# The middle part of a selective scan: the state as weights, C as the stream, and B laid out in groups of four steps

## The chip, the core and the metric

The kernel runs on one core of a Trainium2 chip. The metric is the device time of one launch in microseconds. The engines are PE (TensorE, matmuls; its weight loads are shown apart as PEld), DVE (VectorE), ACT (ScalarE), POOL (GpSimd) and SP (SyncE, which here issues the transfers). TensorE's clock has two levels, 1.2 and 2.4 GHz; the profile gives the granted one as a share, 0.50 or 1.00.

## What is computed

Four layers run one behind the other on 8 sequences of 1024 steps with 128 channels: a state-space layer, two layers of windowed attention, a selective scan and a layer of experts. The change is in the scan, which for each sequence is this (`x` after normalisation, projection and convolution is `xc`, 256 channels; 16 states for a channel):

```python
dt = soft_clamp(softplus(xc @ W_dt.T + b_dt), 0.001, 0.1, 0.5)
Bp, Cp = xc @ W_B.T, xc @ W_C.T
dA = exp(soft_clamp(dt[..., None] * A, -8.0, 8.0, 0.5))
dB = dt[..., None] * Bp[:, :, None, :]
def step(h, inp):
    dA_t, dB_t, x_t, C_t, t = inp
    h = h * dA_t + dB_t * x_t[:, :, None]
    nrm = sqrt(sum(h * h, axis=(1, 2), keepdims=True))
    fac = minimum(20.0 / (nrm + 1e-08), 1.0)
    h = where(t % 10 == 0, h * fac, h)
    y = einsum('bdn,bn->bd', h, C_t) + D_param * x_t
    return (h, y)
x_out = x_ssm * (gate * sigmoid(gate)) @ W_out.T
```

## The kernel before

The scan layer is three functions. `scan_front` (L1355) makes, sequence by sequence, dt, the product of dt and x split into three bf16 parts (`part`), B split likewise (`b_three`), C, the gate and the skip term, and stores all but C to HBM. C stays in SBUF in `c_all`. `scan_core` (L1841) runs the recurrence, and `scan_end` (L2174) multiplies y by the gate and projects it.

`scan_core` goes through time in 104 segments of `SEG` = 10 steps, since the norm of the state is needed every tenth step. Its 16 streams (8 sequences, two halves of 128 channels each) form two groups `g` of 8, so there are 208 half-steps. The 128 partitions of a group are 8 streams by 16 states, and along the row lie 128 channels by `PITCH` = 11 cells of fp32: one for the carry and ten for the steps. Two steps of one channel are neighbours, and two channels of one step lie 44 B apart. In every half-step

- POOL multiplies dt by A in two halves (L2002), makes the padded block of C in `cz` (L2009), and the inverse norm (L2029);
- ACT makes the decay with tanh and exp (L2049, L2051), squares the state (L2069), takes the norm over (L2081) and moves y out of PSUM (`move_y`, L2059);
- PE makes the input u of the scan (L2104), 10 steps in 3 pieces of 47, 46 and 35 columns because of the banks of PSUM, by 72 rows (8 streams by 9 parts); its weights are the 128 columns (stream, state) of one step from `spread`, in which 40 steps are the innermost dimension, so that two weights lie 80 B apart. It makes the outputs (L2113), 10 fp32 matmuls of two passes each, with 80 columns of `cz` as weights (10 steps by 8 streams, those of the other steps zero) and the 128 channels of the state as the stream, and the norm (L2124);
- DVE sets the carry (L2160) and runs the scan (L2168).

PE's order is fixed by the code: outputs of one group, norm, u of the other group. The loop has 13 turns (`TURNS`) of 8 segments (`BODY`), the first unrolled. SP loads dt for two segments and a group (1280 KB, L1923), `part` (360 KB, L1928) and for four segments `spread` in 8 pieces (L1934), and stores y (L1939), each behind the waits ahead of it in the order of the code. Loads run up to two tiles ahead, and `dt`, `part` and B are padded behind the last segment, so that the last turn can load as well; the end of `scan_core` waits for these loads too. At the start SP issues the two dt loads (L1923), three constants (L1944), the `part` loads and the spread loads.

In `scan_front` SP stores B by L1501 in runs of 80 B, and the zero tiles behind the last step by L1464 to L1467. DVE clears these tiles first (L1709 to L1711). SP's waits at L1486 and L1510 are those for the low part of `part` and for the skip term. In `scan_end` L2287 are the transposes of y, L2299 the matmuls of the projection. The two rows of the fourth layer are from its router, L2540.

## Time and profile before

| | us |
|---|---|
| median of 3 runs | 5543.72 |
| lowest and highest | 5540.65, 5547.10 |
| the profiled execution | 5562.51 |
| its span | 5560.7 |
| `scan_front`, `scan_core`, `scan_end` in it, about | 3242–3565, 3565–5041, 5041–5172 |
| PE busy in the span | 4508.7 (81%) |
| DVE, ACT, POOL busy | 3368.8, 2513.4, 2226.5 |

The profile is of one execution, 18.8 us longer than the median. Matmuls are pipelined, and the ends that the profile gives them are modelled: the time that one takes is read from the start of one to the start of the next. A row of a timeline with xcount gathers instructions of one line that follow each other, and its first number is the start of the first. "PEclk" is the mean granted clock in a window, "DMA" the mean busy share of the 16 DMA engines.

### The profile page before, as it was taken

The numbers are of one execution on the slowest core, as the hardware profiler recorded it, in microseconds if no ns is written. First come the engines' busy times: TensorE is split into PE (matmuls) and PEld (weight loads), VectorE is DVE, ScalarE is ACT, GpSimd is POOL, SyncE is SP. The second block draws the span as 40 slices with busy tenths as digits, with TensorE's granted clock in tenths as the row PEclk, the third lists the DMA queues.
The fourth block names the chain that finished last, engine by engine and source line by source line (L and its number), as shares of the span: only waits on it lengthen the run. The fifth ranks groups of instructions, "written<-read, shape, count | busy, mean of one in ns | idle before, by whom it ended". The sixth has DMA issues, their size and how long they took to land. (4 is left out here: it accounts for less than half of the span.)

```text
span 5560.7 us, 89085 instructions
## 1 busy us (share of the span) xinstructions
PE 4508.7 (81%) x30428; PEld 3453.0 (62%) x30428; DVE 3368.8 (61%) x6908; ACT 2513.4 (45%) x5012; POOL 2226.5 (40%) x1951
## 2 busy tenths in 40 slices
PE   7888847777787777878877869499999999996687
PEld 4555526665565555556655635288888888885455
DVE  4455565656666666656566658455555555553688
ACT  3443434445554444444445536444444544441222
POOL 2434342333434343323343313255555555551233
PEclk8888868999998999998888989788898888887888
DMA  0000010000000000000000035555555555558100
GB/s 22 8 15 8 11 48 3 11 3 3 11 2 11 2 11 3 11 3 11 3 3 7 2 103 166 146 153 131 136 134 136 142 140 128 133 135 285 39 23 23
DMA packets 256712, 328.28 MB, mean 59 GB/s; under 512 B 88467, under 2 KB 228542, under 8 KB 237983
## 3 DMA queue, kind: packets, MB, share of 16 engines
q1 hardware_dynamic: 256351, 323.10, 21.9%
q8 instruction: 271, 4.44, 0.3%
q14 instruction: 90, 0.74, 0.0%
HBM read 248.16 MB, written 69.66 MB: 57 GB/s over the span
## 5 line engine op out<-in xcount | busy, mean ns | idle before, releaser
L2113 PE MATMUL c_y<-c_state,c_cz 128*80 128x128 f32 x4160 | 983.0, 406 | 14.3 <-POOL c_cz L2009 9.2
L2113 PEld LDWEIGHTS c_y<-c_state,c_cz 128*80 128x80 f32 x4160 | 765.8, 190 | 151.4 <-issue 12.8
L2002 POOL TENSOR_TENSOR c_dta<-c_dtr,c_a_t 128x640 f32<-128x640 f32 x424 | 663.0, 1565 | 54.1 <-DMA c_dtr<-scan_dt 27.2
L2168 DVE TENSOR_TENSOR_SCAN c_state<-c_decay,c_u 128x1408 f32<-128x1408 f32 x208 | 642.0, 3086 | 8.2
L2104 PE MATMUL c_u<-c_par,c_spread 72*128 72x47 bf16 (+2 forms) x6240 | 419.3, 237 | 66.0 <-DMA c_spread<-scan_b_parts 66.0
L976 PE MATMUL b_bank<-b_w_qkv,b_hT 128*128 x768 | 435.7, 717 | 41.5 <-issue 28.3
L2104 PEld LDWEIGHTS c_u<-c_par,c_spread 72*128 72x128 bf16 x6240 | 419.4, 168 | 66.2 <-issue 66.2
L837 POOL TENSOR_TENSOR b_rstd<-b_var,b_minus_half 128x4 f32<-128x4 f32 x32 | 32.2, 1006 | 1069.2 <-DVE b_var L1136 1069.2
L911 ACT ACTIVATE b_probs<-b_shifted_s 128x512 f32<-128x512 f32 x256 | 161.3, 630 | 542.7 <-DVE b_shifted_s L1226 542.7
L966 PE MATMUL b_bank<-b_ident,b_rot 128*128 128x128 f32 x1024 | 170.5, 321 | 283.0 <-DVE b_rot L1200 283.0
L832 POOL TENSOR_TENSOR b_inv<-b_ss,b_minus_half 128x16 f32<-128x16 f32 x128 | 371.1, 2899 | 0.1
L966 PEld LDWEIGHTS b_bank<-b_ident,b_rot 128*128 128x128 f32 x1024 | 136.5, 165 | 367.8 <-issue 349.9
L2059 ACT ACTIVATE c_ys<-c_y 80x128 f32<-80x128 f32 x208 | 56.8, 273 | 670.8 <-PE c_y L2113 654.7
L2029 POOL TENSOR_TENSOR c_over<-c_norm,c_minus_half 128x1 f32<-128x1 f32 x206 | 111.3, 540 | 568.2 <-ACT c_norm L2081 568.2
L1225 DVE TENSOR_REDUCE b_row_max<-b_bank 128x4 f32<-128x512 f32 x256 | 177.1, 692 | 250.6 <-PE b_bank L1000 179.1
L2157 DVE TENSOR_SCALAR c_fac<-c_over 128x1 f32<-128x1 f32 x206 | 31.7, 154 | 481.6 <-POOL c_over L2029 481.6
L976 PEld LDWEIGHTS b_bank<-b_w_qkv,b_hT 128*128 128x128 f32 x768 | 171.8, 238 | 240.2 <-issue 240.2
L825 POOL TENSOR_TENSOR b_rot_cos<-b_shifted_s,b_tab_now 128x512 f32<-128x512 f32 x128 | 179.8, 1405 | 335.2 <-ACT b_shifted_s L884 335.2
L1200 DVE TENSOR_TENSOR b_rot<-b_rot_sin,b_inv 128x1024 f32<-128x1024 f32 x128 | 264.2, 2064 | 48.3 <-issue 24.7
L2049 ACT ACTIVATE c_decay<-c_dta 128x1280 f32<-128x1280 f32 x210 | 270.1, 1286 | 16.5 <-POOL c_dta L2002 16.5
L2051 ACT ACTIVATE c_decay<-c_decay 128x1280 f32<-128x1280 f32 x210 | 267.8, 1275 | 6.7
L1207 DVE TENSOR_REDUCE b_ss<-b_square 128x16 f32<-128x1024 f32 x128 | 156.2, 1220 | 134.5 <-ACT b_square L883 123.8
(345 smaller groups left out, 10480.3 us busy)
## 6 DMA issues: line engine op xcount, KB each, us to landing
c_dtr<-scan_dt SPq DMA_DIRECT2D x110, 1280.0 KB
c_par<-scan_part SPq DMA_DIRECT2D x108, 360.0 KB
scan_part<-c_part SPq DMA_DIRECT2D x48, 256.0 KB, 4.2
scan_y<-c_ys SPq DMA_DIRECT2D x104, 80.0 KB, 16.3
scan_gate<-c_sg SPq DMA_DIRECT2D x8, 1024.0 KB, 6.7
scan_skip<-c_skip SPq DMA_DIRECT2D x8, 1024.0 KB, 3.9
scan_dt<-c_dt SPq DMA_DIRECT2D x16, 512.0 KB, 5.1
c_yr<-scan_y SPq DMA_DIRECT2D x8, 1024.0 KB, 8.1
```

The lines of the kernel that those rows point to most:

```text
L825: pool.tensor_tensor(rot_cos[:, c % 2, 1], k, wide(tab_now[:, 2, c], 1, [P, H, HD]), ALU.mult)
L832: inv_ready.mark(pool.tensor_tensor(inv[:, c % 2].rearrange("p a h -> p (a h)"), ss[:, c % 2].rearrange("p a h -> p (a h)"), minus_half[:] ...
L966: ins = pe.transpose(bank[6 + a][:, j * P:(j + 1) * P], rot[:, c % 2, a, 2 * j:2 * j + 2].rearrange("p h e -> p (h e)"), ident[:])
L976: ins = pe.matmul(bank[3 * (c % 2) + j][:], hT[:, c * P:(c + 1) * P], w_qkv[:, bass.ds(depth, 1), j].squeeze(1), start=True, stop=True)
L1200: rot_ready.mark(dve.tensor_tensor(rot[:, c % 2].rearrange("p a h e -> p (a h) e"), rot_sin[:, c % 2].rearrange("p a h e -> p (a h) e"), w ...
L1225: own(dve.tensor_reduce(row_max[:, u % 2], of, AX_X, ALU.max))
L2002: return pool.tensor_tensor(dta[g][k][:, d:d + 64].rearrange("p d t -> p t d"), dtr[g][m_k][:, at:at + SEG, d:d + 64], wide(a_t[:, d:d + 6 ...
L2049: act.activation(cells, dta[g][k][:], ACT.Tanh).then_inc(th_ready[g], 1)
L2051: act.activation(cells, cells, ACT.Exp, scale=16.0).then_inc(decay_ready[g], 1)
L2104: ins = pe.matmul(u[g][:, PITCH * lo + cell:PITCH * (hi - 1) + cell + 1:PITCH], spread[g][k][:, :, :, (j % 4) * SEG + t].rearrange("r x n ...
L2113: ins = pe.matmul(yb[g][0:OUT, 0:P], cz[g][j % 2][:, t * OUT:(t + 1) * OUT], state[g][j % 2][:, :, t], start=(t == 0), stop=(t == SEG - 1))
L2168: dve.tensor_tensor_scan(state[g][j % 2][:].rearrange("p d t -> p (d t)"), decay[g][j % 2][:].rearrange("p d t -> p (d t)"), u[g][:, 0:PIT ...
```

## The change

The outputs (now L2131) take the 128 channels of the state as weights and stream the 80 columns of `cz`. So the sums come out with the channels on the partitions, y is gathered in `ys` for four segments, stored with time innermost in runs of 160 B (1024 of them in a store, 52 stores instead of 104), and loaded by `scan_end` as it is used there; the transposes and the multiplications from PSUM become one multiplication for each sequence.

B is stored in groups of four steps (`b_quads`), in three copies: three stores of 16x260x4 elements, runs of 8 B, and two copies from HBM to HBM, for which SP waits for the stores (`b_stored`). These stand ahead of the stores of `part` of the same sequence. In `spread` the weights of one step lie 8 B apart. A spread load is of 9 rows by 10 pieces of 128 B.

The last turn is unrolled as well and leaves out what lies past the last segment, on SP the loads and on POOL and ACT the products and decays; `TAU` is 1040 steps instead of 1100, and the zero tiles are 1152 elements long instead of 8576. The constants are loaded first, and then dt, part and spread group by group. The memsets of `cz` go from DVE to POOL.

```diff
@@ -1344,15 +1344,15 @@
 ROWS = 2 * GRP * TERMS
 PAIR = 2 * SEG
 CHUNK = 4 * SEG
-TAU = 55 * PAIR
-CHUNKS = 28
 SIG = SEG * SEGS
-LEAD = 2
+TAU = SIG
+QUADS = TAU // 4
+LEAD = CHUNK
...
-        zero = sb("zero", [2 * B, (TAU - L - PAD) * P])
-        zero_b = sb("zero_b", [6 * B, (TAU - L - PAD) * P], BF16)
+        zero = sb("zero", [2 * B, PAD * P])
...
@@ -1481,6 +1482,10 @@
             for n in range(B + 2):
                 if n >= 2:
                     m = n - 2
+                    sp.wait_ge(b_stored, 48 * (m + 1))
+                    for j in (1, 2):
+                        sp.dma_start(b_quads[m // GRP, m % GRP, j].rearrange("i q n t -> i (q n t)"),
+                                     b_quads[m // GRP, m % GRP, 0].rearrange("i q n t -> i (q n t)")).then_inc(b_copied, 16)
                     sp.wait_ge(high_ready, m + 1)
...
                     for i in range(3):
-                        sp.dma_start(b_parts[g, :, r, i].rearrange("c n t -> n c t"),
-                                     b_three[:, i].rearrange("n (c t) -> n c t", t=CHUNK)).then_inc(b_stored, 16)
+                        sp.dma_start(b_quads[g, r, 0, i].rearrange("q n t -> n q t"),
+                                     b_three[:, i].rearrange("n (q t) -> n q t", t=4)).then_inc(b_stored, 16)
...
+        spread = [[sb(f"spread{g}{k}", [ROWS, CHUNK // 4, X, NS, 4], BF16) for k in range(2)] for g in range(2)]
...
+        ys = [[sb(f"ys{g}{k}", [P, X, CHUNK]) for k in range(2)] for g in range(2)]
...
             body(0)
-            with eng.Fori(1, TURNS) as it:
+            with eng.Fori(1, TURNS - 1) as it:
                 body(it)
+            body(TURNS - 1)
...
+        def last(it):
+
+            return isinstance(it, int) and it == TURNS - 1
...
             def load_spread(g, n, k):
                 for x in range(X):
-                    sp.dma_start(spread[g][k][TERMS * x:TERMS * (x + 1), x].rearrange("r n t -> r (n t)"),
-                                 b_parts[g, bass.ds(n, 1), x // 2].squeeze(0).rearrange("i n t -> i (n t)").unsqueeze(0).to_broadcast(
-                                     [3, 3, NS * CHUNK])).then_inc(spread_in_k[g][k], 16)
-
-            def store(g, m, k):
-                sp.dma_start(y_out[g, bass.ds(LEAD + 2 * m, 2)].rearrange("s r d -> r s d"), ys[g][k][:]).then_inc(y_stored[g][k], 16)
-
-            for g in range(2):
-                load_dt(g, 0, 0)
+                    sp.dma_start(spread[g][k][TERMS * x:TERMS * (x + 1), :, x].rearrange("r q n t -> r q (n t)"),
+                                 b_quads[g, x // 2, :, :, bass.ds(n * (CHUNK // 4), CHUNK // 4)].rearrange("j i q n t -> (j i) q (n t)")).then_inc(spread_in_k[g][k], 16)
+
+            def store(g, n, k):
+                sp.dma_start(y_out[g, :, :, bass.ds(LEAD + n * CHUNK, CHUNK)].rearrange("x d t -> d x t"), ys[g][k][:]).then_inc(y_stored[g][k], 16)
+
             for to, of in loads:
                 sp.dma_start(to[:], of).then_inc(loaded_w, 16)
             for g in range(2):
+                load_dt(g, 0, 0)
                 load_par(g, 0, 0)
-            for g in range(2):
                 sp.wait_ge(zeroed, 1 + g)
                 load_spread(g, 0, 0)
             for g in range(2):
@@ -1962,29 +1969,32 @@
                     for g in range(2):
                         if j % 2 == 1:
                             m = (j + 3) // 2
+                            if not (last(it) and m + 1 > 3):
+                                sp.wait_ge(zeroed, 3)
+                                sp.wait_ge(dta_ready[g], it * BODY + (j + 3))
+                                load_dt(g, it * (BODY // 2) + m + 1, (m + 1) % 2)
+                            if not (last(it) and m > 3):
+                                sp.wait_ge(zeroed, 3)
+                                sp.wait_ge(mm_u[g], it * BODY + (j + 1))
+                                load_par(g, it * (BODY // 2) + m, m % 2)
+                        if j % 4 == 3 and not last(it):
+                            load_spread(g, it * 2 + (2 + j // 4), (j // 4) % 2)
+                        if j == 1 and past(it):
                             sp.wait_ge(zeroed, 3)
-                            sp.wait_ge(dta_ready[g], it * BODY + (j + 3))
-                            load_dt(g, it * (BODY // 2) + m + 1, (m + 1) % 2)
+                            sp.wait_ge(y_moved[g], it * BODY)
+                            store(g, it * 2 - 1, 1)
+                        if j == 5:
                             sp.wait_ge(zeroed, 3)
-                            sp.wait_ge(mm_u[g], it * BODY + (j + 1))
-                            load_par(g, it * (BODY // 2) + m, m % 2)
-                        if j % 4 == 3:
-                            load_spread(g, it * 2 + (2 + j // 4), (j // 4) % 2)
-                        if j >= 3 and j % 2 == 1 or j == 1 and past(it):
-                            sp.wait_ge(zeroed, 3)
-                            sp.wait_ge(y_moved[g], it * BODY + (j - 1))
-                            store(g, it * (BODY // 2) + (j - 3) // 2, ((j - 3) // 2) % 2)
+                            sp.wait_ge(y_moved[g], it * BODY + 4)
+                            store(g, it * 2, 0)
 
...
                 sp.wait_ge(y_moved[g], SEGS)
-                store(g, SEGS // 2 - 1, 1)
+                store(g, 2 * TURNS - 1, 1)
             for g in range(2):
                 for k in range(2):
-                    sp.wait_ge(y_stored[g][k], 16 * 2 * TURNS)
-                    sp.wait_ge(dt_in_k[g][k], 16 * (2 * TURNS + 1 + (1 - k)))
-                    sp.wait_ge(par_in_k[g][k], 16 * (2 * TURNS + 1))
-                    sp.wait_ge(spread_in_k[g][k], 128 * (TURNS + 1))
+                    sp.wait_ge(y_stored[g][k], 16 * TURNS)
...
             pool.wait_ge(pool_own, 6)
+            for g in range(2):
+                for k in range(2):
+                    pool.memset(cz[g][k][:], 0.0).then_inc(pool_own, 1)
+            pool.wait_ge(pool_own, 10)
             pool.wait_ge(a_ready, 3)
...
+                k = (j // 4) % 2
+                if j % 4 == 0 and past(it):
+                    act.wait_ge(y_stored[g][k], it * 16)
+                at = (j % 4) * SEG
+                act.activation(ys[g][k][:, :, at:at + SEG], yb[g][:, 0:OUT].rearrange("p (t x) -> p x t", t=SEG), ACT.Copy).then_inc(y_moved[g], 1)
...
-                                        spread[g][k][:, :, :, (j % 4) * SEG + t].rearrange("r x n -> r (x n)"),
+                                        spread[g][k][:, ((j % 4) * SEG + t) // 4, :, :, ((j % 4) * SEG + t) % 4].rearrange("r x n -> r (x n)"),
                                         par[g][m % 2][:, at + t, lo:hi], start=True, stop=True)
...
-                    ins = pe.matmul(yb[g][0:OUT, 0:P], cz[g][j % 2][:, t * OUT:(t + 1) * OUT], state[g][j % 2][:, :, t],
+                    ins = pe.matmul(yb[g][:, 0:OUT], state[g][j % 2][:, :, t], cz[g][j % 2][:, t * OUT:(t + 1) * OUT],
                                     start=(t == 0), stop=(t == SEG - 1))
...
         def _(dve):
-            for k in range(2):
-                for g in range(2):
-                    dve.memset(cz[g][k][:], 0.0)
-                    ins = dve.memset(spread[g][k][:], 0.0)
-                    if k == 0 or g == 1:
-                        ins.then_inc(zeroed, 1)
+            for g in range(2):
+                dve.memset(spread[g][0][:], 0.0).then_inc(zeroed, 1)
             dve.wait_ge(a_ready, 2)
             dve.tensor_scalar(a_t[:], a_t[:], -0.5 / (8.0 + 1e-8), None, ALU.mult).then_inc(a_ready, 1)
+            dve.memset(spread[0][1][:], 0.0)
+            dve.memset(spread[1][1][:], 0.0).then_inc(zeroed, 1)
...
-        bank = [ctx.enter_context(nc.psum_tensor(f"c2_bank{n}", [P, 512], F32)) for n in range(8)]
-        ident = sb("ident", [P, P])
+        bank = [ctx.enter_context(nc.psum_tensor(f"c2_bank{n}", [P, 512], F32)) for n in range(4)]
...
                 k = n % DEPTH
-                r = n % GRP
-                of = y_in[n // GRP].rearrange("s (t x) d -> (s t) (x d)", t=SEG)
-                sp.dma_start(yr[:, k], of[FROM:FROM + L, 2 * r * P:2 * (r + 1) * P].rearrange("(c p) e -> p c e", p=P)).then_inc(y_loaded[k], 16)
+                x = 2 * (n % GRP)
+                sp.dma_start(y[:, k], y_in[n // GRP, x:x + 2, :, FROM:FROM + L].rearrange("h d t -> d h t")).then_inc(y_loaded[k], 16)
...
-            sp.dma_start(ident[:], const["ident"]).then_inc(loaded_w, 16)
+            load(0)
+            sp.dma_start(w_out[:], w["W_outT"]).then_inc(loaded_w, 16)
             sp.dma_start(res[:], w["residual_scale"].partition_broadcast(P)).then_inc(loaded_w, 16)
-            sp.dma_start(w_out[:], w["W_outT"]).then_inc(loaded_w, 16)
-            for n in range(DEPTH):
+            for n in range(1, DEPTH):
...
             def out(n):
                 pe.wait_ge(g_loaded[n % DEPTH], 32 * (n // DEPTH + 1))
+                pe.wait_ge(yg_ready, n + 1)
                 for g in range(2):
-                    pe.wait_ge(yg_ready, 4 * n + 2 * g + 2)
                     if n >= 2:
                         pe.wait_ge(os_ready, 2 * (n - 2) + g + 1)
                     for c in range(4 * g, 4 * g + 4):
                         for i in range(2 * K):
                             of = yg[:, n % 2, i % K] if i < K else skip[:, n % DEPTH, i % K]
-                            ins = pe.matmul(bank[4 + 2 * (n % 2) + g][:, (c % 4) * D:(c % 4 + 1) * D], of[:, c * P:(c + 1) * P],
+                            ins = pe.matmul(bank[2 * (n % 2) + g][:, (c % 4) * D:(c % 4 + 1) * D], of[:, c * P:(c + 1) * P],
...
-                if n + 1 < B:
-                    turned(n + 1)
                 out(n)
...
-                for g in range(2):
-                    for q in range(K):
-                        at = slice(512 * g, 512 * (g + 1))
-                        dve.wait_ge(t_y, 4 * n + 2 * g + q + 1)
-                        dve.tensor_tensor(yg[:, n % 2, q, at], bank[2 * g + q][:], sg[:, n % DEPTH, q, at], ALU.mult).then_inc(yg_ready, 1)
+                dve.wait_ge(y_loaded[n % DEPTH], 16 * (n // DEPTH + 1))
+                dve.tensor_tensor(yg[:, n % 2], y[:, n % DEPTH], sg[:, n % DEPTH], ALU.mult).then_inc(yg_ready, 1)
 
             gate(0)
+            dve.wait_ge(res_ready, 1)
+            dve.tensor_scalar(res[:], res[:], 0.5, None, ALU.mult).then_inc(res_ready, 1)
+            dve.wait_ge(res_ready, 2)
...
-    y = scratch("scan_y", [2, LEAD + SEGS, SEG * 2 * GRP, P])
+    y = scratch("scan_y", [2, 2 * GRP, P, LEAD + SIG])
     dt = scratch("scan_dt", [2, GRP, 2, TAU, P])
     part = nc.dram_tensor("scan_part", [2, GRP, 2, 3, TAU, P], BF16, kind="Internal").ap()
-    b_parts = nc.dram_tensor("scan_b_parts", [2, CHUNKS, GRP, 3, NS, CHUNK], BF16, kind="Internal").ap()
+    b_quads = nc.dram_tensor("scan_b_quads", [2, GRP, 3, 3, QUADS, NS, 4], BF16, kind="Internal").ap()
```

On PE in the steady part, the end of u of group 1, the outputs of group 1, the norm of group 0 and the beginning of its u (numbers behind a name are group and buffer). Before:

```order
L2104 MATMUL c1_u1<-c1_par10,c1_spread10 128x35
L2113 MATMUL c1_y1<-c1_state10,c1_cz10 80x128 x10
L2124 MATMUL c1_y0<-c1_ssq0,c1_alike 128x1
L2104 MATMUL c1_u0<-c1_par01,c1_spread00 128x47
L2104 MATMUL c1_u0<-c1_par01,c1_spread00 128x46
L2104 MATMUL c1_u0<-c1_par01,c1_spread00 128x35
```

and after:

```order
L2122 MATMUL c1_u1<-c1_par10,c1_spread10 128x35
L2131 MATMUL c1_y1<-c1_cz10,c1_state10 128x80 x10
L2142 MATMUL c1_y0<-c1_ssq0,c1_alike 128x1
L2122 MATMUL c1_u0<-c1_par01,c1_spread00 128x47
L2122 MATMUL c1_u0<-c1_par01,c1_spread00 128x46
L2122 MATMUL c1_u0<-c1_par01,c1_spread00 128x35
```

The order is the same; in the outputs weights and stream have changed places, 80x128 to 128x80.

On SP at the start of `scan_core` (a_t, alike and own_col are the constants). Before:

```order
L1923 DMA c_dtr<-scan_dt 128x1x2560 x2
L1944 DMA c_a_t<-in_scan_A_logT 128x1x128
L1944 DMA c_alike<-in_const_scan_alike 128x128
L1944 DMA c_own_col<-in_const_scan_own 128x8
L1928 DMA c_par<-scan_part 72x1x2560 x2
L1934 DMA c_spread<-scan_b_parts 9x1x640 x16
L1923 DMA c_dtr<-scan_dt 128x1x2560
```

and after:

```order
L1951 DMA c_a_t<-in_scan_A_logT 128x1x128
L1951 DMA c_alike<-in_const_scan_alike 128x128
L1951 DMA c_own_col<-in_const_scan_own 128x8
L1933 DMA c_dtr<-scan_dt 128x1x2560
L1938 DMA c_par<-scan_part 72x1x2560
L1944 DMA c_spread<-scan_b_quads 9x10x64 x8
L1933 DMA c_dtr<-scan_dt 128x1x2560
L1938 DMA c_par<-scan_part 72x1x2560
L1944 DMA c_spread<-scan_b_quads 9x10x64 x8
L1933 DMA c_dtr<-scan_dt 128x1x2560
```

The constants have moved ahead of the dt loads, and the spread loads of group 0 ahead of the dt and part loads of group 1.

On SP in `scan_front`, one sequence in the middle. Before:

```order
L1498 DMA c_c_all<-c_bc 16x1024 x2
L1501 DMA scan_b_parts<-c_b_three 16x28x40 x3
L1505 DMA scan_dt<-c_dt 128x8x128 x2
L1508 DMA scan_gate<-c_sg 128x2048
L1510 DMA scan_skip<-c_skip 128x2048
L1489 DMA scan_part<-c_part 128x8x128 x6
L1475 DMA scan_base<-c_xn 128x8x128
```

and after:

```order
L1503 DMA c_c_all<-c_bc 16x1024 x2
L1506 DMA scan_b_quads<-c_b_three 16x260x4 x3
L1510 DMA scan_dt<-c_dt 128x8x128 x2
L1513 DMA scan_gate<-c_sg 128x2048
L1515 DMA scan_skip<-c_skip 128x2048
L1487 DMA scan_b_quads<-scan_b_quads 16x3120 x2
L1494 DMA scan_part<-c_part 128x8x128 x6
L1476 DMA scan_base<-c_xn 128x8x128
```

The stores of B have more and shorter runs, and two copies stand ahead of the six part stores.

## Rows read from the trace of the kernel before

**Rows 1.** Windows: us, then busy per engine, PEclk, DMA share, GB/s.

```profile
3225.00:3565.00 340.00, 252.66 (x864) 139.66 (x862) 235.61 (x420) 182.40 (x285) 99.23 (x59) 0.89 0.54 152
3600.00:5017.00 1417.00, 1366.59 (x10769) 1211.62 (x10767) 766.26 (x621) 687.31 (x1243) 809.28 (x834) 0.86 0.54 137
5041.00:5180.00 139.00, 83.54 (x640) 81.84 (x640) 51.45 (x161) 26.96 (x66) 32.22 (x18) 0.79 0.88 286
3650.00:3685.00 35.00, 32.02 (x240) 29.32 (x240) 22.10 (x18) 14.96 (x30) 24.63 (x26) 0.76 0.55 184
```

**Rows 2.** Waits of 3600 to 5017: total us, times, longest.

```profile
ACT c_ys L2059 <- PE c_y L2113: 650.4, 201, 4.8
...
POOL c_dta L2002 <- DMA c_dtr<-scan_dt: 27.2, 4, 9.1
```

**Rows 3.** Timeline of TensorE around 4205: start, us, instruction.

```profile
4202.58 2.04 PE L2104 MATMUL c_u<-c_par,c_spread 72*128 72x47 bf16 x30
4204.45 4.72 PE L2113 MATMUL c_y<-c_state,c_cz 128*80 128x128 f32 x20
4208.99 0.37 PE L2124 MATMUL c_y<-c_ssq,c_alike 128*128 128x1 f32 x2
4209.22 2.00 PE L2104 MATMUL c_u<-c_par,c_spread 72*128 72x47 bf16 x30
```

**Rows 4.** Timeline of TensorE around 4685.

```profile
4684.52 2.31 PE L2104 MATMUL c_u<-c_par,c_spread 72*128 72x47 bf16 x30
4686.64 4.10 PE L2113 MATMUL c_y<-c_state,c_cz 128*80 128x128 f32 x17
```

**Rows 5.** Windows around these half-steps and one of layer four.

```profile
4202.40:4205.70 3.30, 3.30 (x39) 3.03 (x39) 1.16 (x3) 3.03 (x5) 2.56 (x4) 1.00 0.49 126
4205.80:4209.10 3.30, 3.30 (x17) 3.28 (x16) 2.43 (x1) 0.15 (x2) 1.21 (x1) 0.50 0.60 129
4682.60:4687.00 4.40, 2.92 (x34) 2.93 (x35) 0.29 (x2) 2.27 (x3) 1.97 (x2) 0.50 0.53 149
5231.90:5233.80 1.90, 1.88 (x17) 1.88 (x17) 1.75 (x5) 0.00 (x0) 0.00 (x0) 1.00 0.00 0
```

**Rows 6.** Timeline of TensorE, the router of the fourth layer.

```profile
5231.93 1.95 PE L2540 MATMUL d_bank<-d_router,d_xnT 128*128 128x8 f32 x16 [0.74 <-ACT d_xnT L2510]
5233.73 2.49 PE L2547 MATMUL d_bank<-d_xnT,d_w 128*128 128x512 f32 x5
```

**Rows 7.** Timeline of TensorE, output projection of the third layer.

```profile
5066.53 0.61 PE L2299 MATMUL c_bank<-c_w_out,c_yg 128*128 128x128 f32 x4
5066.97 0.61 PE L2299 MATMUL c_bank<-c_w_out,c_skip 128*128 128x128 f32 x4
```

**Rows 8.** Timeline of SyncE (SPq: DMA issues), end of the middle part.

```profile
5024.51 3.71 SPq L1939 DMA_DIRECT2D scan_y<-c_ys  x3
5041.41 0.36 SPq L2238 DMA_DIRECT2D c_ident<-in_const_ident  x1
```

**Rows 9.** Timeline of ScalarE there, the last move of y.

```profile
5017.48 0.27 ACT L2059 ACTIVATE c_ys<-c_y 80x128 f32<-80x128 f32 x1 [4.26 <-PE c_y L2113]
```

**Rows 10.** The page, part 6: median us from issue to landing.

```profile
scan_part<-c_part SPq DMA_DIRECT2D x48, 256.0 KB, 4.2
```

**Rows 11.** Timeline of SyncE, start of the middle part.

```profile
3578.11 17.57 SPq L1934 DMA_DIRECT2D c_spread<-scan_b_parts  x16
```

**Rows 12.** Timeline of TensorE there, the first matmuls.

```profile
3596.77 4.46 PE L2104 MATMUL c_u<-c_par,c_spread 72*128 72x47 bf16 x60 [65.98 <-DMA c_spread<-scan_b_parts]
```

**Rows 13.** Timeline of VectorE, start of the front part.

```profile
3244.64 7.21 DVE L1709 MEMSET c_zero<- 16x8576 f32 x1 [6.27 <-issue]
```

**Rows 14.** Timeline of SyncE, the shift in the attention layer.

```profile
882.22 6.52 SPq L784 DMA_DIRECT2D b_rot_cos<-b_xr  x1
```

**Rows 15.** Waits of SyncE from 3242 to 3565.

```profile
SPq L1510 <- DVE c_skip L1795: 70.4, 8, 12.3
SPq L1486 <- DVE c_part L1780: 66.9, 8, 11.5
```

59 lines of the change are left out of this document (22 added, 37 removed).

## The prediction

> **What bounds the kernel now.** I read the stages by window first, then the groups and waits of the longest stage, then single half-steps. The scan's middle part, 3600 to 5017 us, is a quarter of the span, and in it TensorE is busy 1366.59 of 1417 us, while POOL has 809, DVE 766 and ScalarE 687 [rows 1]. Divided by its 208 half-steps (104 segments, two groups) this is 6.81 us each, of which POOL fills 3.89, DVE 3.68 and ScalarE 3.30. The waits agree: ScalarE waits 650.4 us for the outputs of TensorE, and POOL only 27.2 us for a transfer, in 4 waits [rows 2]. A half-step is 30 bf16 matmuls for u, 10 fp32 matmuls in two passes, 20, for the outputs, and a small norm. One of them has u from 4202.58 to 4204.45, 1.87 us or 62 ns each, the outputs to 4208.99, 4.54 us or 227 ns a pass, and norm to 4209.22, 0.23 us: 6.64 us in all [rows 3]. What the change does to those 62 and 227 ns is nearly the whole forecast; transfers, end, start and front are small terms.
>
> **What sets the 62 and the 227 ns.** That u ran at the granted clock of 1.00 (2.4 GHz); at 0.50 (1.2 GHz) another takes 2.12 us (4684.52 to 4686.64), 71 ns each [rows 3 to 5]. A block bound by cycles would halve from the one level to the other, so at 1.2 GHz the 71 ns may be cycles and at 2.4 GHz the 62 are something else; the cycles alone would be at most 36 ns there. The outputs of the same half-step ran mostly at 0.50 [rows 5], and still in step at 227 ns, although contiguous passes cost half that at 1.00: 128 weights with 8 streamed columns take 1.80 us for 16, 112 ns [rows 5, 6], and 128 streamed columns against 128 contiguous weights 0.44 us for 4, 110 ns [rows 7]. What differs is the step in SBUF: the state is read at 44 B, and 227/128 is 1.77 ns per element. The spread weights of u are read at 80 B; 62 ns for 128 weights is what four parallel reads of 32 elements at 1.9 ns would give. So I take strided reads as the bound of both, and independent of the clock.
>
> The Trainium skill ("SBUF — State Buffer", the section "Door 1: The DMA port swizzle") says that SBUF has lines of 16 bytes, that two hits in a line are needed for full bandwidth, and that a step of up to four fp32 or eight bf16 elements is free. By that rule weights 8 B apart are free and state elements 44 B apart are not, whichever side of the matmul reads them. The rows above agree on the 44 and the 80 B; no row here shows 8 B. By the rule the sum is the one below; if 8 B weren't free, it would be that of the second rival.
>
> **The change, part by part.** The sum is made against the profiled run, 5562.5 us, which is 18.8 above the median of 5543.7.
>
> u: its weights come to lie 8 B apart. Bounds: nothing gained (62 ns) and the cycles alone (36 ns, or 1.07 us for 30). I take 38 ns, 1.15 us, nearest the cycles, because one line would then hold two elements. Gain 0.72 us in a half-step, 0 where the clock is low. I take 198 of 208 half-steps as having u at the full clock, since with a mean of 0.86 the low stretches that I looked at lie mostly over outputs, as the one in rows 5: 143 us.
>
> Outputs: the state becomes the weights (128, at 44 B) and C streams (80 contiguous). Bounds: 112 ns a pass, as contiguous weights do [rows 6], and 227 plus 80 streamed columns not hidden, 80 × 110/128 = 69, so 296 ns. I take 227, since the strided read is only moved from one port to the other, and loads lie beside streaming in rows 7. Gain 0. The half-step becomes 0.2 + 1.15 + 4.54 = 5.9 us, still over POOL's 3.89.
>
> Transfers: each half-step is now shorter with the same dt and part bytes. The DMA share is 0.54 at 137 GB/s [rows 1], or 0.93 MB a half-step; in 5.9 us that is 158 GB/s, and 1024 runs of 160 B a store and 128-B pieces in spread add runs. Other stretches of this kernel carried 184 GB/s at 0.55 and 286 GB/s at 0.88 [rows 1]. Bounds 0 and 0.1 us in every half-step, +21 us; I take +14. Queued behind a late dt load on SP are the part, spread and store issues; POOL's products would wait for it.
>
> End of the core: part and spread loads stand on SP ahead of the last y stores, which are issued at 5024.51, though the last outputs are moved by 5017.75; the next stage begins at 5041.41, 23.7 us later [rows 8, 9]. The unrolled last turn leaves loads past the end out. What stays is a store and its landing: 13 us at most, as here behind loads (from 5028.2), and 4.2 us as the part stores land in the front [rows 10]. I take a stretch of 9 to 10, nearer the latter since no load is in its way: −14.
>
> Start of the core: u first waits 65.98 us, for spread, whose 16 issues take 17.57 us from 3578.11 [rows 11, 12]. Now group 0 is loaded whole before group 1: its spread issues end some 8 us earlier. But group 1's end where they did, and the second half-step needs it: −5 (0 to −8).
>
> Front: the zero tile's 7.21 us, ahead of the first statistics, shrink by 1152/8576 to 1.0 [rows 13], the bf16 one's behind it likewise; but the input must land too, so −7 (0 to −9).
>
> Front stores: B goes out as 3 stores of 4160 runs of 8 B, then two copies, and SP now waits for the stores before the part stores, the base store and the next loads. The nearest row of short runs is the shift in the attention layer, 508 runs on one engine, after which the next issue is held for 6.52 us, 13 ns a run [rows 14]. Over 16 engines 4160 runs are 3.4 us, 3 stores 10 us of each sequence. Between them and the part stores SP already waits 70.4/8 + 66.9/8 = 17 us in each sequence [rows 15], which covers it: +3. Without the cover, if 4160 runs took 14 us each, 43 us would stand against a sequence's 33: 8 × 10, +80.
>
> End layer: 128 transposes and 32 multiplies from PSUM go, but its DMA share is 0.88 and TensorE fills 84 of 139 us [rows 1], so transfers bind it; 4-KB runs for 1-KB ones and an earlier first load: −4. The copies of C, memsets moved to POOL and the later residual scale lie beside waits: 0.
>
> Sum: −143 + 14 − 14 − 5 − 7 + 3 − 4 = −156, so 5406 profiled, 5388 on the scale of the median.
>
> **Rivals.**
> The state loads fast: if weights at 44 B cost 112 to 150 ns a pass, the outputs take 2.2 to 3.0 us and TensorE some 3.6 to 4.3; then POOL's 3.9 and the transfers bind: 0.93 MB at 184 GB/s [rows 1] is 5.1 us. With 5.1 for 6.6 it gives 5543.7 − 27 − 1.5 × 208 ≈ 5205. For it: weights and streams have separate reads, and u's 128 weights in 62 ns show that weights can come faster than one in 1.77 ns. Against: those are bf16, and 227/128 looks like a price of the element.
>
> u isn't relieved (the layout doesn't do what it is laid out for): 8 B apart is still not contiguous. Then only the ends count, −14 − 5 − 7 + 3 − 4 = −27: 5517. Against: 62 ns is 1.9 ns for each of 32 elements at 80 B, nearly the 1.77 of 44 B, so it looks like a price of lines.
>
> Slower, by the clock: TensorE is granted 1.00 and 0.50 by turns [rows 5]; with 80 streamed columns for 128 and the 128 × 80 shape turned, the low level might come to stay. Then u is 2.12 us for 1.87 [rows 3, 4], and norm and the strided outputs some 0.05 more: 0.3 × 200 = 60, less 27: 5577. It turns slower only when over 80% of the half-steps have u at 0.50 (0.72 gained against 0.25 to 0.30 lost). The Trainium skill ("TensorE: Matmul & The Clock Gate", "Part 1: The HAM clock gate") ties the granted clock to how busy the array has been; by that rule 5577 would be the time if the new shapes keep it less busy. The mean of 0.86 [rows 1] shows that the middle part already leaves the upper level at times, with TensorE all but always busy.
>
> Slower, by the load: the state's weight load isn't hidden behind the stream before it, so a pass costs up to 296 ns. The half-step is 0.2 + 1.15 + 5.92 = 7.27 against 6.64: +131 − 27, about 5648. It decides from some 265 ns a pass: 35 × 20 ns cancels the gain of u, and 27 us of ends are worth 6 ns more. Against: passes in rows 7 load 128 weights and stream 128 columns in 110 ns, so loads run beside streams there.
>
> The Trainium skill ("TensorE: Matmul & The Clock Gate", "Part 2: What happens when you issue a matmul") says that weights and stream are read through two independent ports and that the next tile's weights load while the present one streams. By it a pass is the longer of the two, 227, and not their sum; rows 7 agree for contiguous weights.
>
> **How the numbers follow.** Forecast 0.45, its own range 5340 to 5450 (u 36 to 45 ns, outputs 220 to 235, transfers 0 to +30, front stores up to +20). Fast state load 0.15, around 5205. u not relieved 0.12, 5517. Low clock 0.15, 5577. Load not hidden, or front stores uncovered, 0.13, about 5650 with 5500 to 5560 for halfway cases. The range takes the forecast, most of the fast case, the unrelieved one and most of the low clock: 5190 to 5590. About 0.2% (11 us) is what a measurement can tell from none. Faster by more: 0.45 + 0.15 + 0.12, less 0.02 for an unrelieved case whose ends give nothing, 0.70; within 0.05, from that and halfway cases; slower 0.25.
>
> **What would show it.** In the profile after, u's 30 matmuls should span 1.1 to 1.2 us and 20 passes 4.5; the mean granted clock should stay near 0.86; ScalarE should still wait for the outputs, some 500 us; the next stage should start about 10 us after the last move; the front should stay within 5 us of its length and POOL's wait for dt loads should stay under 30 us. A pass other than 227 ns, u over 50 ns or a clock near 0.6 in the middle part would each prove the forecast wrong, in the direction named above.

## The result, and the profile after

The changed kernel takes 5810.3 us (5798.7 to 5818.3) against 5545.4 us: a ratio of 1.0479, 95% interval 1.0447 to 1.0511. That is 265 us slower, where 157 us faster was forecast, and 220 us above the range. The profiled execution has a span of 5814.4 us.

The two traces were cut at the same places: SyncE's first issue of each stage, the first matmul of u, the last move of y.

| stage | before | after | difference | forecast |
|---|---|---|---|---|
| `scan_front` | 322.8 | 437.4 | +114.5 | −4 |
| first issue of `scan_core` to first u | 31.2 | 21.1 | −10.1 | −5 |
| first u to last move of y | 1421.0 | 1596.5 | +175.5 | −129 |
| last move to next stage | 23.7 | 3.2 | −20.4 | −14 |
| `scan_end` | 131.2 | 125.3 | −5.9 | −4 |

These add up to the 253.7 us by which the spans differ, so the other layers are unchanged. The small terms came out as forecast or better. All of the loss is in two places, the front and the steady part of the core.

The windows of the page's columns (us, busy per engine, PEclk, DMA share, GB/s) for the three stages; they answer to [rows 1]:

```profile
3245.00:3682.00 437.00, 257.58 (x832) 140.96 (x832) 192.99 (x385) 183.88 (x280) 91.12 (x58) 0.79 1.12 118
3710.00:5299.00 1589.00, 1547.30 (x10780) 1545.67 (x10781) 764.25 (x620) 695.59 (x1239) 798.86 (x828) 0.50 0.53 118
5303.00:5430.00 127.00, 70.07 (x512) 68.75 (x512) 52.56 (x137) 26.96 (x66) 34.99 (x18) 0.78 0.89 300
```

In the front the DMA engines are now busy nearly throughout while moving less per second, 118 GB/s for 152. (The share sums the times of the packets; above 1 it means that they overlap on the engines.) In the core the granted clock is 0.50 for the whole of 1589 us, where it was 0.86. POOL, DVE and ScalarE do the same work as before.

TensorE's timeline in the core (start, us, instruction), for [rows 3]:

```profile
4293.01 0.51 PE L2142 MATMUL c_y<-c_ssq,c_alike 128*128 128x1 f32 x2
4293.38 2.29 PE L2122 MATMUL c_u<-c_par,c_spread 72*128 72x47 bf16 x30
4295.48 5.18 PE L2131 MATMUL c_y<-c_cz,c_state 128*128 128x80 f32 x20
4300.45 0.51 PE L2142 MATMUL c_y<-c_ssq,c_alike 128*128 128x1 f32 x2
```

u takes 2.10 us, 70 ns a matmul, which is what it took at the low level before [rows 4]. The outputs take 4.97 us, 249 ns a pass instead of 227, and norm 0.37 instead of 0.23. The period is 7.44 us.

SyncE in one sequence of the front (its waits before are [rows 15]):

```profile
3316.26 14.99 SPq L1506 DMA_DIRECT2D scan_b_quads<-c_b_three  x3
3331.29 12.02 SPq L1510 DMA_DIRECT2D scan_dt<-c_dt  x2
3343.36 2.50 SPq L1513 DMA_DIRECT2D scan_gate<-c_sg  x1
3345.90 1.07 SPq L1515 DMA_DIRECT2D scan_skip<-c_skip  x1
3349.14 1.33 SPq L1487 DMA_DIRECT2D scan_b_quads<-scan_b_quads  x2
3350.59 8.94 SPq L1494 DMA_DIRECT2D scan_part<-c_part  x6
```

Three stores of B hold SyncE for 14.99 us and the two dt stores behind them for 12.02 us, with their queues full. The waits of the front, from 3242 to 3660, show what became of the cover:

```profile
SPq L1487 <- DMA scan_b_quads<-c_b_three: 16.4, 7, 4.1
SPq L1510 <- DVE c_dt L1807: 12.2, 6, 4.4
SPq L1515 <- DVE c_skip L1800: 10.1, 1, 10.1
```

The 70.4 and 66.9 us in which SyncE waited for VectorE, eight times each, are down to 10.1 us, once, for the skip store (now L1515) and to nothing for `part`. SyncE is held at its issues instead: added up, they take 342 us of the front's 437, and took 113 of 323 before. The transfers of the front have become its bound.

### The profile page after: what moved, and what is told of

The parts are those of the page before. It is cut to its first block and busy times, and to the rows that moved or that the text cites. A ratio compares the mean times of both kernels' runs of the same rounds, so it can differ in the third digit from the quotient of the medians.

```text
span 5814.4 us, 88328 instructions
## 1 busy us (share of the span) xinstructions
PE 4685.7 (81%) x30300; PEld 3777.4 (65%) x30300; DVE 3330.8 (57%) x6880; ACT 2524.2 (43%) x5008; POOL 2212.1 (38%) x1947
## 5 line engine op out<-in xcount | busy, mean ns | idle before, releaser
L2131 PE MATMUL c_y<-c_cz,c_state 128*128 128x80 f32 x4160 | 1077.2, 454 | 11.2 <-POOL c_cz L2023 8.3
L2131 PEld LDWEIGHTS c_y<-c_cz,c_state 128*128 128x128 f32 x4160 | 1048.2, 346 | 11.5 <-issue 11.5
L2016 POOL TENSOR_TENSOR c_dta<-c_dtr,c_a_t 128x640 f32<-128x640 f32 x416 | 648.5, 1560 | 59.7 <-DMA c_dtr<-scan_dt 54.0
L2122 PE MATMUL c_u<-c_par,c_spread 72*128 72x47 bf16 (+2 forms) x6240 | 477.3, 276 | 132.3 <-DMA c_spread<-scan_b_quads 129.7
L2122 PEld LDWEIGHTS c_u<-c_par,c_spread 72*128 72x128 bf16 x6240 | 481.5, 153 | 132.8 <-issue 120.4
L2076 ACT ACTIVATE c_ys<-c_y 128x80 f32<-128x80 f32 x208 | 49.6, 238 | 829.7 <-PE c_y L2131 829.7
L825 POOL TENSOR_TENSOR b_rot_cos<-b_shifted_s,b_tab_now 128x512 f32<-128x512 f32 x128 | 181.9, 1421 | 337.0 <-ACT b_shifted_s L884 337.0
## 6 DMA issues: line engine op xcount, KB each, us to landing
scan_y<-c_ys SPq DMA_DIRECT2D x52, 160.0 KB, 16.1
scan_gate<-c_sg SPq DMA_DIRECT2D x8, 1024.0 KB, 10.1
scan_skip<-c_skip SPq DMA_DIRECT2D x8, 1024.0 KB, 10.1
```

Source lines behind the costliest of these rows:

```text
L825: pool.tensor_tensor(rot_cos[:, c % 2, 1], k, wide(tab_now[:, 2, c], 1, [P, H, HD]), ALU.mult)
L2016: return pool.tensor_tensor(dta[g][k][:, d:d + 64].rearrange("p d t -> p t d"), dtr[g][m_k][:, at:at + SEG, d:d + 64], wide(a_t[:, d:d + 6 ...
L2122: ins = pe.matmul(u[g][:, PITCH * lo + cell:PITCH * (hi - 1) + cell + 1:PITCH], spread[g][k][:, ((j % 4) * SEG + t) // 4, :, :, ((j % 4) * ...
L2131: ins = pe.matmul(yb[g][:, 0:OUT], state[g][j % 2][:, :, t], cz[g][j % 2][:, t * OUT:(t + 1) * OUT], start=(t == 0), stop=(t == SEG - 1))
```

## The experiments

Three theories were to be told apart: that the front's loss is the 8-B runs, or the copies and the new wait; that the low clock comes from the outputs' new form, or from the layout of B; and what the forecast's 38 ns and 227 ns were worth. The later runs ask what stood between the forecast and the measured time once these were mended. Each run was paired with runs of the kernel before on the same chip. Where no interval is given, there was one run or the interval was wide.

**c_as_weights.** The changed kernel with the outputs of before.

```diff
-ins = pe.matmul(yb[g][:, 0:OUT], state[g][j % 2][:, :, t], cz[g][j % 2][:, t * OUT:(t + 1) * OUT],
+ins = pe.matmul(yb[g][0:OUT, 0:P], cz[g][j % 2][:, t * OUT:(t + 1) * OUT], state[g][j % 2][:, :, t],
```

> The changed kernel with the outputs made as before (C as 80 weights, the state streamed at 44 B, y stored and turned as before); B in groups of four and the shorter start and end are kept. Theory: the low clock of the middle part comes from the outputs' new form alone. Then the granted clock returns to about 0.85, u falls to some 38 ns a matmul, an output pass is 227 ns, the half-step 5.9 us, the front stays at 437 us: about 5500 us. Rival 1, the clock falls because of the new layout of B: clock near 0.5, u 71 ns, half-step 6.9 us, about 5710 us. Rival 2, weights 8 B apart are no faster than 80 B apart: clock 0.85, u 61 ns, half-step 6.6 us, about 5640 us.

Measured: 5636 us (two runs, 5618 and 5654), 1.0187 of before (1.0096 to 1.0278), where the theory has 5500. The total is the one of rival 2, but its reason isn't. The timeline of TensorE:

```profile
4200.95 0.30 PE L2137 MATMUL c_y<-c_ssq,c_alike 128*128 128x1 f32 x2
4201.11 1.31 PE L2117 MATMUL c_u<-c_par,c_spread 72*128 72x47 bf16 x30
4202.25 4.72 PE L2126 MATMUL c_y<-c_state,c_cz 128*80 128x128 f32 x20
4206.80 0.30 PE L2137 MATMUL c_y<-c_ssq,c_alike 128*128 128x1 f32 x2
```

u takes 1.14 us, 38 ns a matmul, the outputs 4.55 us and the period is 5.84 us, all as forecast; the clock of the core is 0.91. So 8 B between weights is enough, and the low clock is no effect of B's layout. But from the first u to the next stage it takes 1387 us, 6.7 a half-step, and the front takes 455 us, 18 more than in the trace of the changed kernel with the same stores. The waits of the core say where the 0.8 us are:

```profile
ACT c_ys L2071 <- DMA scan_y<-c_ys: 216.5, 39, 11.2
...
PE c_y L2126 <- ACT c_norm L2093: 90.0, 29, 8.5
POOL c_dta L2012 <- DMA c_dtr<-scan_dt: 45.0, 6, 11.1
```

ScalarE waits 216.5 us for y stores, 39 times, and through it TensorE 90 us before the outputs: the two y tiles come free too late. The same wait was 16.1 us in the kernel before.

**b_by_chunks.** The changed kernel with B stored, loaded and read as before (28 chunks less the two past the end).

```diff
-sp.dma_start(b_quads[g, r, 0, i].rearrange("q n t -> n q t"),
-             b_three[:, i].rearrange("n (q t) -> n q t", t=4)).then_inc(b_stored, 16)
+sp.dma_start(b_parts[g, :, r, i].rearrange("c n t -> n c t"),
+             b_three[:, i].rearrange("n (c t) -> n c t", t=CHUNK)).then_inc(b_stored, 16)
...
-spread[g][k][:, ((j % 4) * SEG + t) // 4, :, :, ((j % 4) * SEG + t) % 4]
+spread[g][k][:, :, :, (j % 4) * SEG + t]
```

> The changed kernel with B's path as before (runs of 80 B, no copies, weights 80 B apart); the state as weights and the shorter start and end are kept. Theory: the front goes back from 437 to about 316 us, and the middle part stays at the low clock with 7.4 us a half-step: about 5690 us. Rival, the layout of B makes the clock fall: clock 0.85, a half-step of 6.6 us or less, about 5520 us.

Measured: 5683 us, ratio 1.0271 (1.0223 to 1.0320), as the theory has it. The window of its core:

```profile
3575.00:5158.00 1583.00, 1550.06 (x10782) 1548.76 (x10782) 764.14 (x621) 703.74 (x1239) 802.67 (x828) 0.50 0.50 118
```

The clock is 0.50 with the old layout of B as well. So it is the new form of the outputs that brings it down, whatever B's layout.

**only_loads.** Both paths, of B and of the outputs, as before; what is left of the change is the unrolled last turn, the short zero tiles and the new order at the start.

```diff
-TAU = 55 * PAIR
+TAU = SIG
...
+            body(TURNS - 1)
```

> The kernel before with only the last turn unrolled, no loads past the end, short zero tiles and the new order at the start of the middle part. Theory: as the terms of the forecast for front, start and end: the front 7 us shorter, the start 5 to 10, the end 14 to 20: about 5515 us. Rival, the loads left out were hidden and the start waits for the last spread load as before: 5535 to 5545 us.

Measured: 5514.6 us (8 runs), ratio 0.9965 (0.9945 to 0.9984), the theory's number. The next stage starts 2.2 us after the last move; the last y store is not late any more:

```profile
4979.56 0.27 ACT L2067 ACTIVATE c_ys<-c_y 80x128 f32<-80x128 f32 x1 [4.26 <-PE c_y L2122]
4982.02 1.28 ACT L2272 ACT_TABLE_LOAD   x1 [2.19 <-PEq L1843]
```

**long_runs.** The changed kernel, B stored with the same bytes in longer runs.

```diff
-sp.dma_start(b_quads[g, r, 0, i].rearrange("q n t -> n q t"),
-             b_three[:, i].rearrange("n (q t) -> n q t", t=4)).then_inc(b_stored, 16)
+sp.dma_start(b_quads[g, r, 0, i].rearrange("q n t -> (q n t)").rearrange("(n c t) -> n c t", n=NS, t=CHUNK),
+             b_three[:, i].rearrange("n (c t) -> n c t", t=CHUNK)).then_inc(b_stored, 16)
```

> The changed kernel, whose stores of B write the same bytes in runs of 80 B instead of 8 B, so that B lies in a wrong order and y is not the reference's; the copies and waits are kept. Theory: the runs of 8 B cost the front its 115 us; it falls from 437 to about 320 us and the total to about 5695 us. Rival, the copies from HBM to HBM and the wait for the stores make the front long: it stays near 430 us and the total at 5810 us. The middle part should not change: clock 0.5, 7.44 us a half-step.

Measured: 5696.9 us, ratio 1.0297 (1.0242 to 1.0352). The front is 319 us with copies and wait in place, and the core unchanged:

```profile
3235.00:3554.00 319.00, 249.49 (x832) 136.60 (x832) 218.02 (x385) 180.96 (x280) 97.41 (x58) 0.91 0.54 161
3580.00:5169.00 1589.00, 1547.40 (x10782) 1545.85 (x10782) 765.04 (x621) 694.97 (x1239) 798.07 (x828) 0.50 0.52 118
```

```profile
3341.50 1.50 SPq L1506 DMA_DIRECT2D scan_b_quads<-c_b_three  x3
3343.05 1.12 SPq L1510 DMA_DIRECT2D scan_dt<-c_dt  x2
```

The three stores hold SyncE for 1.50 us instead of 14.99, the dt stores for 1.12 instead of 12.02. So the whole of the front's loss is the length of the runs: 118 us, 15 for each of the 8 sequences. (Other runs with the stores of the changed kernel have a front of 450 to 455 us, so it can be 136.) This is the loss after what was covered. The traces also record every packet of the DMA engines with its size and time, and have the price itself: 100096 packets of 8 B in the changed kernel's front, 44 ns of an engine each on the average, against 13 ns for a packet of 80 B in the kernel before.

**stream_128.** The changed kernel with more columns behind the same weights; the 48 more are written beside the outputs and not read.

```diff
-ins = pe.matmul(yb[g][:, 0:OUT], state[g][j % 2][:, :, t], cz[g][j % 2][:, t * OUT:(t + 1) * OUT],
+ins = pe.matmul(yb[g][:, 0:P], state[g][j % 2][:, :, t], cz[g][j % 2][:, t * OUT:t * OUT + P],
```

> The changed kernel, whose outputs stream 128 columns of the C block instead of 80 (48 more that nobody reads). If the fewer streamed columns hold the clock low: the granted clock of the middle part comes back to 0.8 or more, u takes 1.2 us instead of 2.1, a pass 227 to 250 ns, and the kernel gets faster by up to 150 us although it computes more (5660 us or so). If the form itself (state as weights) does it: clock 0.5, a pass of 247 to 290 ns, 5810 to 5990 us.

Measured: 5654 us in one run, 156 us less than the changed kernel for more arithmetic. Its window and timeline:

```profile
3710.00:5130.00 1420.00, 1331.44 (x10789) 1328.50 (x10786) 766.97 (x622) 673.57 (x1240) 798.15 (x828) 0.93 0.56 132
```

```profile
4303.83 1.30 PE L2122 MATMUL c_u<-c_par,c_spread 72*128 72x47 bf16 x30
4304.97 5.17 PE L2131 MATMUL c_y<-c_cz,c_state 128*128 128x128 f32 x20
4309.98 0.28 PE L2142 MATMUL c_y<-c_ssq,c_alike 128*128 128x1 f32 x2
```

The clock is 0.93, u is back at 1.14 us, norm at 0.15. The outputs take 5.01 us, as long as at 0.50 with 80 columns: a pass with weights 44 B apart costs some 250 ns at either level. Same weights and same order; the only difference in the code is what streams. A half-step is 6.30 us in this stretch but 6.84 on the average: POOL now waits 117.7 us for dt loads, against 41.0 in the changed kernel.

**state_flat.** The changed kernel with contiguous weights.

```diff
-state[g][j % 2][:, :, t]
+state[g][j % 2][:].rearrange("p d t -> p (d t)")[:, t * P:(t + 1) * P]
```

> The changed kernel, whose outputs take 128 contiguous elements of the state tile as weights instead of 128 that lie 44 B apart; these are the wrong elements, so y is not the reference's. If the step of 44 B costs the 247 ns of a pass at the low clock: 213 ns, as contiguous weights at 0.50 elsewhere, 4.3 us for 5.0, and some 140 us less, 5670 us. If the 247 ns are the load and the stream in a row at the low clock: no change, 5810 us.

Measured: 5707 us in one run, 37 more than expected, of which the front of 452 us is 15. The outputs take 4.33 us, 216 ns a pass, at a clock of 0.50:

```profile
4301.75 4.53 PE L2131 MATMUL c_y<-c_cz,c_state 128*128 128x80 f32 x20
4306.08 0.51 PE L2142 MATMUL c_y<-c_ssq,c_alike 128*128 128x1 f32 x2
```

So at the low level contiguous weights and the 80 columns cost the cycles of the load, about twice the 112 ns of [rows 6]. The router of the kernel before has the same load with 8 streamed columns at the low level, 16 passes from 5187.98 to 5191.41 us, 214 ns each: the 72 columns more cost 2 ns, so the load hides the stream. The 44 B cost 33 ns a pass on top, even there.

**deep_y_long_runs.** c_as_weights and long_runs together, with four y tiles for each group.

```diff
-ys = [[sb(f"ys{g}{k}", [OUT, 2, P]) for k in range(2)] for g in range(2)]
+ys = [[sb(f"ys{g}{k}", [OUT, 2, P]) for k in range(4)] for g in range(2)]
...
-                k = (j // 2) % 2
+                k = (j // 2) % 4
```

> The outputs as before (C as weights, state streamed), B in groups of four but stored in runs of 80 B as in long_runs, so that B lies in a wrong order and y is not the reference's, and four y tiles for each group instead of two. Theory: in c_as_weights u did take 1.14 us and the outputs 4.54, but 206 us of ScalarE's waits were for y stores; with four tiles they vanish and a half-step takes 5.85 us: with a front of 319 us the total is 5360 to 5400 us, the forecast's number. Rival: the transfers themselves are the limit, and the wait turns up at dt or part loads; a half-step then stays at 6.4 us or more: about 5480 to 5520 us.

Measured: 5503.8 us (5463 to 5547 in 8 runs, a wide spread), ratio 0.9947 (0.9911 to 0.9983). The wait for y stores is gone, and the rival was right: it turned up at the loads. The trace is of the fastest of the eight.

```profile
POOL c_dta L2012 <- DMA c_dtr<-scan_dt: 138.3, 35, 11.5
...
PE c_u L2117 <- DMA c_par<-scan_part: 68.1, 24, 7.5
```

```profile
3575.00:4938.00 1363.00, 1247.01 (x10779) 1034.72 (x10780) 765.42 (x621) 679.99 (x1239) 799.74 (x828) 0.92 0.56 137
```

The whole core moves 137 GB/s at a share of 0.56, as the kernel before did with a longer half-step. From 3700 to 4800 us the packet records have at least one packet in flight all the time and exactly 8 for half of it.

**state_80.** deep_y_long_runs with a shorter stream.

```diff
-state[g][j % 2][:, :, t]
+state[g][j % 2][:, 0:80, t]
```

> As deep_y_long_runs, but the outputs stream only 80 of the 128 channels of the state (C as weights; y is not the reference's). If fewer streamed columns hold the clock low whichever operand streams: clock near 0.5 and u at 71 ns. If only the state as weights does that: clock 0.85 or more, u 38 ns. A pass is 80 x 1.77 = 142 ns in either case, the outputs 2.84 us, and the transfers or POOL limit the half-step to some 5 us: 5250 to 5400 us.

Measured: 5510 us in one run, outside the 5250 to 5400 expected and no faster than with 128 channels although a pass takes 144 ns (4212.25 to 4215.12 for 20):

```profile
4212.25 3.05 PE L2126 MATMUL c_y<-c_state,c_cz 128*80 128x80 f32 x20
4215.12 0.30 PE L2137 MATMUL c_y<-c_ssq,c_alike 128*128 128x1 f32 x2
...
4228.52 1.73 PE L2117 MATMUL c_u<-c_par,c_spread 72*128 72x47 bf16 x22 [8.93 <-DMA c_par<-scan_part]
```

```profile
3580.00:4985.00 1405.00, 984.14 (x10782) 975.54 (x10781) 766.26 (x622) 686.30 (x1239) 797.61 (x828) 0.71 0.56 133
```

TensorE stands idle for a third of the time, before u for part loads. 133 GB/s at 0.56: the transfers are the bound, and it is the one of the run before. The mean clock of 0.71 mixes stretches with and without waits. While TensorE doesn't wait (4211.0 to 4219.5) the granted clock is 1.00 and u takes 1.14 us; behind the wait for part (4228.5 to 4232.0) it is 0.50. So 80 streamed columns a pass don't hold the clock low by themselves, with passes of 144 ns; with the 249 ns of the changed kernel and the 216 of state_flat they went with 0.50 throughout.

**wide_dt.** deep_y_long_runs with dt loads that read 16 rows, each for 8 partitions, instead of 8 for 16.

```diff
-dt_in[g, :, :, bass.ds(m * PAIR, PAIR)].rearrange("b h t d -> (b h) (t d)").unsqueeze(1).to_broadcast([X, NS, PAIR * P])
+dt_in[g].rearrange("b h (a t) d -> (b h a) t d", a=2)[:, bass.ds(m * 8, PAIR)].rearrange("r t d -> r (t d)").unsqueeze(1).to_broadcast([2 * X, NS // 2, PAIR * P])
```

> deep_y_long_runs, whose dt loads read 16 different rows of HBM, each for 8 partitions, instead of 8 rows for 16 partitions each; the bytes written are the same, but the rows are the wrong ones, so y is not the reference's. In the middle part of deep_y_long_runs eight packets were in flight half of the time and seldom fewer, and 126.7 us of POOL's and 68.1 us of TensorE's waits were for dt and part loads. Theory: a load with 8 source rows keeps 8 of the 16 DMA engines busy and these are the limit; with 16 rows the waits go and the half-step is 5.85 us: 5370 to 5400 us. Rival: the limit is the memory or the whole path at 143 GB/s: 5460 to 5500 us as before.

Measured: 5385.8 us, two runs, ratio 0.9720 (0.9675 to 0.9765): with this the forecast's 5388 is met. Its waits in the core, and the window of its steady part below that of deep_y_long_runs:

```profile
POOL c_dta L2012 <- DMA c_dtr<-scan_dt: 14.7, 4, 6.8
```

```profile
3700.00:4900.00 1200.00, 1132.17 (x9838) 936.84 (x9837) 698.72 (x568) 620.52 (x1134) 730.71 (x756) 0.93 0.57 143
3700.00:4800.00 1100.00, 1058.78 (x9302) 866.33 (x9301) 658.61 (x537) 588.29 (x1074) 690.13 (x716) 0.96 0.69 148
```

The share rises from 0.57 to 0.69 and the rate from 143 to 148 GB/s, the wait for dt falls from 138.3 to 14.7 us and the one for part is gone. In the packet records exactly 16 packets are in flight for 0.32 of the time where it was 8 for 0.51, and for 0.22 of the time there is none: the transfers have room again. (Over the whole cores the rates are 137 and 145 GB/s.) The same bytes are spread over more engines. The Trainium skill ("DMA: Bandwidth & Descriptors", "Rules for kernel authors") says that an outermost dimension smaller than 16, such as that of a broadcast, confines a transfer to at most as many engines; the two runs agree.

**built_b.** A way to weights 8 B apart without short runs: B is stored in runs of 80 B, loaded compactly, and VectorE multiplies it by a column that is 1 in the nine rows of a stream, which also writes the zeros.

```diff
+dve.tensor_scalar(spread[g][k][:, :, x], stage[g][k][:].rearrange("r n (q t) -> r q n t", t=4), own_nine[:, x:x + 1], None,
+                  ALU.mult).then_inc(built[g], 1)
```

> B stored in runs of 80 B as before and loaded compactly; VectorE builds the groups of four steps in SBUF, 16 products of 640 elements for each four segments; outputs as before, four y tiles, shorter start and end. Theory: VectorE rises from 3.7 to some 5 us a half-step and stays under TensorE's 5.85, the front is 316 us, u takes 1.14 us, and the transfers limit the middle part as in deep_y_long_runs: 5460 to 5520 us. Rival: the products hold up the scans, and a half-step is 6.5 us or more: over 5530 us.

Measured: 5561 us in one run. The front and u are as expected, but VectorE waits for the compact tiles, in order with its scans:

```profile
DVE c_spread L2159 <- DMA c_stage<-scan_b_parts: 323.8, 43, 15.7
...
PE c_y L2139 <- ACT c_junk L2083: 141.8, 26, 11.9
```

323.8 us in 43 waits, 15.7 at most: with the transfers at their bound the small loads come late too. A late one now holds up the scans behind it, and through the square of the state TensorE's norm (141.8 us). The expectation had only the length of the products, not this wait; neither of its sides names it.

**built_b_dt16.** built_b, with dt stored twice in the front and loaded as 16 rows.

```diff
-dt = scratch("scan_dt", [2, GRP, 2, TAU, P])
+dt = scratch("scan_dt", [2, GRP, 2, 2, TAU, P])
...
+dt_in[g, :, :, :, bass.ds(m * PAIR, PAIR)].rearrange("b h a t d -> (b h a) (t d)").unsqueeze(1).to_broadcast([2 * X, NS // 2, PAIR * P])
```

> built_b with dt stored twice in the front, so that the dt loads read 16 rows. Theory: the transfers no longer limit, the half-step is 5.85 to 5.95 us, the front at most 10 us longer: 5370 to 5420 us. Rival 1: the doubled dt stores lengthen the front by 30 us or more. Rival 2: VectorE's products limit and it stays where built_b is.

Measured: 5404.6 us (5401.4 to 5411.1), ratio 0.9756 (0.9721 to 0.9792), 2.4% faster than the kernel before. Its lines, waits and timeline:

```profile
L2161 DVE TENSOR_SCALAR c_spread<-c_stage,c_own_nine 72x640 bf16<-72x640 bf16 x398 | 182.7, 499 | 31.5 <-DMA c_stage<-scan_b_parts 31.5
```

```profile
DVE c_spread L2161 <- DMA c_stage<-scan_b_parts: 31.5, 14, 2.9
```

```profile
4206.11 1.30 PE L2121 MATMUL c_u<-c_par,c_spread 72*128 72x47 bf16 x30
4207.25 4.71 PE L2130 MATMUL c_y<-c_state,c_cz 128*80 128x128 f32 x20
4211.78 0.30 PE L2141 MATMUL c_y<-c_ssq,c_alike 128*128 128x1 f32 x2
4211.94 1.30 PE L2121 MATMUL c_u<-c_par,c_spread 72*128 72x47 bf16 x30
```

The period is 5.83 us. The products cost 0.5 us each and lie in VectorE's idle time, its wait for the tiles falls from 323.8 to 31.5 us. From the first issue of the front to the first of the core it is 316.6 us, so the doubled dt stores are hidden.

**loads_dt16.** The same without the products: spread as in the kernel before.

```diff
-spread[g][k][:, ((j % 4) * SEG + t) // 4, :, :, ((j % 4) * SEG + t) % 4]
+spread[g][k][:, :, :, (j % 4) * SEG + t]
```

> built_b_dt16 with the spread tile as in the kernel before (weights of u 80 B apart, no products on VectorE): the shorter start and end, four y tiles and dt stored twice. Theory: TensorE's 6.57 us a half-step is the bound and the wider loads are hidden, so it stays at only_loads plus the longer front: 5505 to 5530 us, and the gain of built_b_dt16 needs both. Rival: the wide loads by themselves take away waits spread over the middle part: 5450 to 5480 us.

Measured: 5520.6 us (6 runs), ratio 0.9962 (0.9950 to 0.9975), as the theory has it. Wider loads are worth nothing while u takes 1.85 us, and a faster u is worth little without them (deep_y_long_runs): the 116 us between this and built_b_dt16 need both.

## Why the prediction was wrong, step by step

**What bounds the kernel** was read rightly: TensorE, 6.6 us a half-step, with strided reads as the price. In c_as_weights u took 38 ns a matmul and an output pass 227 ns, the two numbers of the sum. In wide_dt, which has the outputs of before, long runs of B, more y tiles and wider dt loads, the time from first u to last move is 1291 us, and the forecast's is 1421 − 129 = 1292; its total is 5386 against 5388. What failed were the steps that took other things as unchanged or covered.

**Front stores: "4160 runs are 3.4 us ... 10 us of each sequence", "which covers it: +3".** The step that failed is the size; the cover held. SyncE's issues took 13 us of a sequence before and 43 of 46 us in the changed kernel (means of the seven periods from one B store to the next): 30 us more, where the sum has 10. What is left of the period fell from 19 to 3 us. So 16 us were covered, nearly the 17 of [rows 15], and the other 14, in each of 8 sequences, are the front's loss. The size was off because the shift's 13 ns a run [rows 14] are for runs of 256 B, and the runs of 8 B took 44 ns of an engine each. Over 16 engines, 12480 of them are 34 us a sequence. The bound of +80 was passed too, +114.5. Its 14 us for 4160 runs were enough (44 ns makes 11), but it set the stores against the sequence's 33 us, when they come on top of the transfers that are already there, a share of 0.54 [rows 1].

**Outputs: "I take 227, since the strided read is only moved from one port to the other".** As weights the same elements at 44 B cost 249 ns a pass, at 0.50 (changed kernel) as at 0.93 (stream_128). That is 0.43 us a half-step, 89 us of the 175. It lies inside the bounds of 112 and 296, and the choice was mis-sized: elements 44 B apart are dearer to read as weights than as a stream. A pass isn't the sum of load and stream: at the low level 80 streamed columns cost 216 ns and 8 cost 214 (state_flat, the router), and in stream_128 128 columns take no longer than 80 did.

**The clock: given 0.15 as a rival, and as a case of 5577 us.** It came in full: 0.50 through 1589 us. u 2.10 for 1.87 us and norm 0.37 for 0.23 are 77 us of the core's loss against the kernel before; against the forecast's u it is 0.95 us a half-step, 198 us. The mechanism was the rival's, fewer streamed columns: with 128 columns for 80 and nothing else changed the clock was 0.93 again. It is not the number of columns alone, since state_80 was granted 1.00 in such a stretch with 80 of them in shorter passes. The chance was too low because TensorE was busy all the time before and after, and the low stretches of the kernel before lay over outputs [rows 5], in which the change was made. That was evidence for the rival in the trace's own rows, and the prediction used it only to say that u ran at the upper level (which it did, in 193 of 206 half-steps). Why a TensorE that is busy 1547 of 1589 us is granted the lower level, no run here shows.

**The rivals were added up as if only one could come.** The low clock was priced with outputs of 4.54 us, the slow load with a clock of 1.00. Both came, and the front with them. The three terms together, +60 for the clock, +90 of the load and +118 for the front less 27 for the ends, without the gain of u, are 5544 + 241 = 5785, near the 5810 measured; alone none gives more than 5650. The range held each and not two of them.

**Transfers: "I take +14", "Other stretches of this kernel carried 184 GB/s at 0.55".** This step was wrong too, hidden in the changed kernel by its slow TensorE. To take the forecast's time the core has to move 145 GB/s (wide_dt), and it had 137 (deep_y_long_runs, 6.6 us a half-step on the average), since the dt loads kept only some of the engines busy: the core took 1368 us for 1291, 77 us and not 14. The trace of the kernel before had the sign: from 3700 to 4800 us exactly 8 packets were in flight for half of the time, and none for 0.02 of it, so the other half of its share of 0.54 [rows 1] was not free room. The 184 GB/s were a stretch of 35 us. With front and clock mended and the outputs of before, deep_y_long_runs gave 5504 and not 5388.

**Right:** u relieved by weights 8 B apart (38 ns), the end (−20 for −14, since the last stores had no load ahead), the start (−10 for −5), the end layer (−5.9 for −4); only_loads, with the shorter end and start and the short zero tiles but not the new end layer, is 21 us faster by the medians, where these terms of the forecast make −26. The signs named in advance ("a pass other than 227 ns, u over 50 ns or a clock near 0.6") were the right ones, and all three came: 249 ns, 70 ns and 0.50. That wide_dt's 5386 meets 5388 is no success of the forecast: that kernel has other outputs, runs of B, y tiles and dt loads than the changed one. It is in part luck besides, since start and end gave 18 us more than the sum has.

## What to carry to other kernels

A wait of the issuing engine covers a transfer for its own length and no more, so the size of the transfer has to be right: take the price of a short run from a row with runs of that length (8 B cost 44 ns here, 80 B 13), and add it to what the queues already carry. Price rivals in combination where the edit is one and touches several resources: changing which operand streams changed the pass and the clock together. And where the DMA share is flat and near one half, ask how many rows the outermost dimension of the largest load has, before counting on the other half.

## What the runs showed of the hardware

- fp32 elements 44 B apart cost 1.77 ns each as a stream and 1.94 ns each as weights (227 and 249 ns for 128), at a granted clock of 0.50 and at 0.93 alike; contiguous weights at 0.50 took 216 ns.
- bf16 weights 8 B apart: 38 ns for a matmul of 43 columns on the average; 80 B apart: 62 ns.
- A core that is 97% busy with matmuls can be granted 0.50 for 1.6 ms, and streaming 48 useless columns more for every fp32 weight tile brought it to 0.93 and made the kernel 156 us faster (one run). With 80 streamed columns in passes of 144 ns a stretch in which TensorE didn't wait had 1.00 (state_80, 4211.0 to 4219.5).
- Packets of 8 B from SBUF to HBM took 44 ns of an engine each, those of 80 B 13 ns, so the same bytes in longer runs took 118 us off the front; a store of 4160 such runs holds the issuing engine some 5 us when it is followed by others.
- The same 1280 KB read as 16 source rows for 8 rows brought the DMA share from 0.57 to 0.69 and the packets in flight from mostly 8 to mostly 16. The totals were 5463 to 5547 us in 8 runs before, and 5384 and 5388 in 2 after.
